# Four-layer graph network on one core: source histogram in the edge network instead of the GCN layer, bf16 one-hots with the step innermost, one-hots turned by bf16 products

### What is the reference?

```python
# layer 0: attention: gather k, v rows by src, score with q[dst], sum by dst
# layer 1 (GCN): gather x@W rows by src, scale, sum by dst
# layer 2 (edge network):
x = concat([node_features[src], node_features[dst], edge_features])
h = relu(x @ W1.T + b1)
messages = h @ W2.T + b2
agg = segment_sum(messages, dst)          # then a GRU cell with node_features
# layer 3:
out_deg = clip(segment_sum(ones, src), 1.0)      # the source histogram
in_deg  = clip(segment_sum(ones, dst), 1.0)
h = embeddings * (out_deg ** -0.5)[:, None]
out = segment_sum(h[src], dst) * (in_deg ** -0.5)[:, None]
```

### Which lines change?

The two source one-hots and their products leave layer 1's loop and go into layer 2's: VectorE makes them between the sum with the destination rows and the adding to `acc`, TensorE multiplies them before the messages are summed, and the histogram lies in bank 7 of PSUM. Layer 2's turned attributes then all go to bank 6. The destination one-hots of layers 1 and 3 and both source one-hots are compared from bf16 tables against a bf16 iota, with the step as the innermost of the output's dimensions, so the weights of a product are read with a stride of four elements. In layers 0 and 2 the one-hot stays f32, but the turn reads the upper 16 bits of each element as bf16, with a stride of two, and multiplies by a bf16 identity. The square root and the reciprocal of the degrees move behind layer 2, and set-up gains the bf16 iota, the bf16 identity and a second copy of the destination table.

```diff
-        ohp = oh[...].bitcast(BF16)[:, 0:R * U * P].rearrange("p (k u n) -> p k u n", k=R, u=U)
-        olo = oht[...].bitcast(BF16).rearrange("p (k u n) -> p k u n", k=R, u=U)
-        ohi = prod[...].bitcast(BF16)[:, 0:R * U * TILES].rearrange("p (k u n) -> p k u n", k=R, u=U)
+        ohp = oh[...].bitcast(BF16)[:, 0:R * U * P].rearrange("p (k n u) -> p k n u", k=R, u=U)
+        ohv = oh[...].bitcast(BF16).rearrange("p (k u n w) -> p k u n w", k=R, u=U, w=2)
+        spare = y[:, :, :].rearrange("p t d -> p (t d)").bitcast(BF16)
+        olo = spare[:, 0:R * U * P].rearrange("p (k n u) -> p k n u", k=R, u=U)
+        ohi = spare[:, R * U * P:R * U * (P + TILES)].rearrange("p (k n u) -> p k n u", k=R, u=U)
...
-        def one_hot(dve, n, i, k, extra=False):
+        def one_hot(dve, n, i, k):
...
+            if n in (0, 2):
                 ins = nc.vector.tensor_tensor(
+                    oh[:, kk, :, :], iota[:, :].unsqueeze(1).to_broadcast([P, U, P]),
+                    dloc[:, bass.ds(at, U)].unsqueeze(2).to_broadcast([P, U, P]), ALU.is_equal)
+            else:
+                ins = nc.vector.tensor_tensor(
+                    ohp[:, kk, :, :], iota4[:, :, :],
+                    dloc16[:, bass.ds(at, U)].unsqueeze(1).to_broadcast([P, P, U]), ALU.is_equal)
             ins.then_inc(L[n]["oh"], 1)
+
+        def source_one_hots(dve, i, k):
+
+            at = (i * R + k) * U
+            nc.vector.tensor_tensor(olo[:, k, :, :], iota4[:, :, :], slo[:, bass.ds(at, U)].unsqueeze(1).to_broadcast([P, P, U]), ALU.is_equal)
+            nc.vector.tensor_tensor(ohi[:, k, :, :], iota4[:, 0:TILES, :], shi[:, bass.ds(at, U)].unsqueeze(1).to_broadcast([P, TILES, U]),
+                                    ALU.is_equal).then_inc(s_srcs, 1)
...
-                    mm = nc.tensor.matmul(to, ohp[:, k, u, :], gatp[:, k, u, m * D:(m + 1) * D], ...
+                    mm = nc.tensor.matmul(to, ohp[:, k, :, u], gatp[:, k, u, m * D:(m + 1) * D], ...
...
         def turn_onehot(pe, n, at, kk, b):
             for u in range(U):
-                mm = nc.tensor.transpose(ps[:, b, u * P:(u + 1) * P], oh[:, kk, u, :], ident[:, :])
+                mm = nc.tensor.matmul(ps[:, b, u * P:(u + 1) * P], ohv[:, kk, u, :, 1], identb[:, :], start=True, stop=True)
...
             # TensorE, layer 1
-                    add_rows(pe, 1, i, k)
-                    for u in range(U):
-                        mm = nc.tensor.matmul(ps[:, HIST, 0:TILES], olo[:, k, u, :], ohi[:, k, u, :], start=False, stop=False, ...
-                    mm.then_inc(s["agg"], 1)
+                    add_rows(pe, 1, i, k).then_inc(s["agg"], 1)
...
             # TensorE, layer 2
-                    nc.tensor.transpose(ps[:, 7 - b, 0:P], att[:, k1, :, :], ident[:, :]).then_inc(s_atc, 1)
+                    nc.tensor.transpose(ps[:, 6, 0:P], att[:, k1, :, :], ident[:, :]).then_inc(s_atc, 1)
+                    pe.wait_ge(s_srcs, i * R + k + 1)
+                    for u in range(U):
+                        mm = nc.tensor.matmul(hist, olo[:, k, :, u], ohi[:, k, :, u], start=False, stop=False, skip_group_check=True)
+                    mm.then_inc(s_counted, 1)
                     sum_messages(pe, 2, i * R + k, (k - 1) % R, D)
...
             # VectorE, layer 1
-                    one_hot(dve, 1, i, k, True)
+                    one_hot(dve, 1, i, k)
...
             # VectorE, layer 2
                     v.tensor_tensor(prod[:, b, :]..., ps[:, 2 + b, 0:U * D]..., gat[:, k, :, 0:D], ALU.add).then_inc(s["used"], 1)
+                    dve.wait_ge(s_counted, g + 1)
+                    source_one_hots(dve, i, k)
                     accumulate(dve, 2, g, k, 2, places, D)
```

More of the change, by code:

```diff
@@ L95, in build_gnn @@
         dloc = sb("dloc", [P, SPAD])
+        dloc16, slo, shi = sb("dloc16", [P, SPAD], BF16), sb("slo", [P, SPAD], BF16), sb("shi", [P, SPAD], BF16)
         sidx = sb("sidx", [P, SPAD], I32)
-        slo, shi = sb("slo", [P, SPAD]), sb("shi", [P, SPAD])
         tpk = sb("tpk", [1, 2 + SPAD // U], I32)
@@ L114, in build_gnn @@
         gatp = gat[:, :, :, :].rearrange("p k u d -> p (k u d)").bitcast(BF16).rearrange("p (k u d) -> p k u d", k=R, u=U)
-        ohp = oh[:, :, :, :].rearrange("p k u n -> p (k u n)").bitcast(BF16)[:, 0:R * U * P].rearrange("p (k u n) -> p k u n", k=R, u=U)
-        olo = oht[:, :, :, :].rearrange("p a u n -> p (a u n)").bitcast(BF16).rearrange("p (k u n) -> p k u n", k=R, u=U)
-        ohi = prod[:, :, :].rearrange("p a n -> p (a n)").bitcast(BF16)[:, 0:R * U * TILES].rearrange("p (k u n) -> p k u n", k=R, u=U)
+        ohp = oh[:, :, :, :].rearrange("p k u n -> p (k u n)").bitcast(BF16)[:, 0:R * U * P].rearrange("p (k n u) -> p k n u", k=R, u=U)
+        ohv = oh[:, :, :, :].rearrange("p k u n -> p (k u n)").bitcast(BF16).rearrange("p (k u n w) -> p k u n w", k=R, u=U, w=2)
+        spare = y[:, :, :].rearrange("p t d -> p (t d)").bitcast(BF16)
+        olo = spare[:, 0:R * U * P].rearrange("p (k n u) -> p k n u", k=R, u=U)
+        ohi = spare[:, R * U * P:R * U * (P + TILES)].rearrange("p (k n u) -> p k n u", k=R, u=U)
         tiles_at = lambda at, width: gat[:, :, :, :].rearrange("p k u d -> p (k u d)")[:, at:at + GT * width].rearrange("p (t d) -> p t d", d=width)
@@ L126, in build_gnn @@
         zeros = sb("zeros", [P, U * W0])
-        zerob = sb("zerob", [P, P], BF16)
+        zerob, identb = sb("zerob", [P, P], BF16), sb("identb", [P, P], BF16)
+        iota4 = sb("iota4", [P, P, U], BF16)
         ones = sb("ones", [1, P])
@@ L172, in build_gnn @@
         SUM_BANKS = -(-TILES * D // 512)
-        HIST = SUM_BANKS
-        assert 512 % D == 0 and HIST < 8
+        hist = ps[:, 7, 0:TILES]
+        assert 512 % D == 0 and SUM_BANKS < 8
         zero16 = zeros[:, :].bitcast(BF16)[:, 0:512]
@@ L203, in build_gnn @@
         s_gates, s_gact = sem("gates_ready"), sem("gates_done")
-        s_hist = sem("sources_counted")
+        s_hist, s_srcs, s_counted = sem("sources_counted"), sem("source_onehots"), sem("source_group_counted")
         s_whole, s_part = sem("rows_to_split"), sem("rows_rounded")
@@ L342, in next_indices @@
             nc.scalar.copy(idx[:, k, :], sidx[:, bass.ds((i * R + k + R) * U, U)]).then_inc(L[n]["idx"], 1)
-        def one_hot(dve, n, i, k, extra=False):
+        def one_hot(dve, n, i, k):
             kk = k % R
             at = (i * R + k) * U
[L348 to L355, removed]
-                ins = nc.vector.tensor_tensor(
-                    ohi[:, kk, :, :], iota[:, 0:TILES].unsqueeze(1).to_broadcast([P, U, TILES]),
-                    shi[:, bass.ds(at, U)].unsqueeze(2).to_broadcast([P, U, TILES]), ALU.is_equal)
-            ins.then_inc(L[n]["oh"], 1)
+            if n in (0, 2):
+                ins = nc.vector.tensor_tensor(
+                    oh[:, kk, :, :], iota[:, :].unsqueeze(1).to_broadcast([P, U, P]),
[4 more added lines that the diff above has]
+                    dloc16[:, bass.ds(at, U)].unsqueeze(1).to_broadcast([P, P, U]), ALU.is_equal)
+            ins.then_inc(L[n]["oh"], 1)
+        def source_one_hots(dve, i, k):
[3 more added lines that the diff above has]
+                                    ALU.is_equal).then_inc(s_srcs, 1)
         def tile_of(eng, packed, u):
@@ L407, in add_rows @@
                 for m in range(PIECES):
-                    mm = nc.tensor.matmul(to, ohp[:, k, u, :], gatp[:, k, u, m * D:(m + 1) * D], start=False, stop=False,
+                    mm = nc.tensor.matmul(to, ohp[:, k, :, u], gatp[:, k, u, m * D:(m + 1) * D], start=False, stop=False,
                                           skip_group_check=True)
@@ L765, in copy_table @@
                     act.wait_ge(s_tabt, n + 1)
+                    if t == 1:
+                        nc.scalar.copy(dloc16[:, j * P:(j + m) * P], ps[:, n % 2, 0:m * P])
                     nc.scalar.copy(tables[t][:, j * P:(j + m) * P], ps[:, n % 2, 0:m * P]).then_inc(s_bcc, 1)
@@ L802, in _ @@
                     next_indices(act, 1, i, k)
-            root_of_degrees(slice(2, 3))
             root(0)
@@ L820, in _ @@
                     act.wait_ge(s_atc, i * R + k + 2 + R)
-                    nc.scalar.copy(attT[:, 1 - b, :], ps[:, 7 - b, 0:P]).then_inc(s["clip"], 1)
+                    nc.scalar.copy(attT[:, 1 - b, :], ps[:, 6, 0:P]).then_inc(s["clip"], 1)
                     act.wait_ge(s["used"], i * R + k + 5)
@@ L836, in tanhs @@
                 nc.scalar.activation(a, a, ACT.Tanh).then_inc(s_gact, 1)
+            root_of_degrees(slice(2, 3))
             proj_act(act, 4, 0)
@@ L915, in _ @@
             s = L[1]
-            nc.tensor.matmul(ps[:, HIST, 0:TILES], zerob[:, :], zerob[:, 0:TILES], start=True, stop=False, skip_group_check=True)
             whole_sums(pe, 1, True)
@@ L919, in _ @@
                 for k in range(R):
-                    add_rows(pe, 1, i, k)
-                    for u in range(U):
```

(23 more changed lines are left out.)

### Where does the old version spend its time?

How to read it: one execution, slowest core, us unless ns; L and a number is a source line. 1 busy time by engine, 2 the same in 40 slices (tenths; PEclk the granted TensorE clock), 3 DMA queues, 4 the chain that set the end, 5 groups by cost and what they waited for, 6 DMA issues and landing times.

```text
span 8745.6 us, 140721 instructions
## 1 busy us (share of the span) xinstructions
PE 5005.7 (57%) x29794; PEld 4311.8 (49%) x29799; DVE 2962.9 (34%) x7922; ACT 1326.2 (15%) x3996; POOL 6261.7 (72%) x6499
## 2 busy tenths in 40 slices
PE   6888888888422222222268898999884222222222
PEld 5888888887311111111158788888874111111111
DVE  5554454455433222323343333333332111111111
ACT  2222222222100000000012222222222000000000
POOL 4777777776377777777747777777772777777776
PEclk7555555555555555555556766666665555555555
DMA  2222222222111111111112222222210111111111
GB/s 65 65 65 65 65 65 64 65 65 58 28 38 38 37 37 37 37 37 38 38 34 39 39 40 39 39 39 39 39 36 24 39 39 39 39 40 39 39 39 43
DMA packets 482197, 387.84 MB, mean 44 GB/s; under 512 B 368642, under 2 KB 376581, under 8 KB 480547
## 3 DMA queue, kind: packets, MB, share of 16 engines
q0 software_dynamic: 207680, 319.84, 14.6%
q1 hardware_dynamic: 274499, 67.80, 3.8%
HBM read 375.87 MB, written 38.45 MB: 47 GB/s over the span
## 4 chain that ended last, share of the span: by engine, by line
DMA 37%; PE 18%; POOL 18%; issue 14%; DVE 9%; DVEq 3%; ACT 1%; POOLq 1%; ACTq 0%; SPq 0%
DMA gat<-rows,idx 26%; POOL gat L329 18%; PE ps L408 12%; DMA gat<-kv_rows,idx 10%; DVE acc L378 2%; DVEq L378 2%; DVE oh L349 2%; PE ps L446 2%; PE ps L277 2%; DVEq L367 1%; PE ps L462 1%; PE ps L922 1%; DVE sc L1160 1%; PE ps L474 1%; DVE prod L1239 1%
## 5 line engine op out<-in xcount | busy, mean ns | idle before, releaser
L329 POOL DMA_INDIRECT gat<-rows,idx x4848 | 4703.5, 970 | 1858.7 <-issue 1379.7
L408 PE MATMUL ps<-gat,oh 128*128 128x64 bf16 x9696 | 1056.7, 238 | 3079.1 <-DMA gat<-rows,idx 3073.6
L408 PEld LDWEIGHTS ps<-gat,oh 128*128 128x128 bf16 x9696 | 594.4, 117 | 3532.7 <-issue 3278.0
L349 DVE TENSOR_TENSOR oh<-iota,dloc 128x512 bf16<-128x512 f32 (+1 forms) x1618 | 1121.9, 694 | 3308.4 <-PE ps L408 1729.9
L329 POOL DMA_INDIRECT gat<-kv_rows,idx x1616 | 1529.9, 947 | 518.5 <-issue 438.2
L474 PEld LDWEIGHTS ps<-qy,oht 128*128 128x128 f32 x6464 | 1384.9, 303 | 58.1 <-issue 1.3
L474 PE MATMUL ps<-qy,oht 128*128 x6464 | 1371.3, 384 | 0.9 <-ACT oht L778 0.9
L446 PEld LDWEIGHTS ps<-msg,oh 128*128 128x128 f32 x6480 | 1340.8, 305 | 5.3 <-DVE msg L1138 2.8
L446 PE MATMUL ps<-msg,oh 128*128 128x69 f32 (+1 forms) x6480 | 1333.7, 378 | 5.0 <-DVE msg L1138 2.6
L462 PE MATMUL ps<-ident,oh 128*128 128x128 f32 x3240 | 825.8, 405 | 406.8 <-DVE oh L349 404.5
L342 ACT COPY idx<-sidx 128x4 int32 x1616 | 305.8, 189 | 4014.7 <-DMA gat<-rows,idx 4010.6
(11 more groups left out here) (207 smaller groups left out, 2283.6 us busy)
## 6 DMA issues: line engine op xcount, KB each, us to landing
gat<-rows,idx POOLq DMA_INDIRECT x4848, 2.4
att<-attr_s SPq DMA_DIRECT2D x1620, 16.0 KB
gat<-kv_rows,idx POOLq DMA_INDIRECT x1616, 2.5
attr_s<-in_edge_attr SPq DMA_DIRECT2D x100, 250.0 KB, 2.9
kv_rows<-stage SPq DMA_DIRECT2D x1, 1792.0 KB, 8.2
kv_rows<-stage SPq DMA_DIRECT2D x1, 1344.0 KB, 6.2
rows<-acc SPq DMA_DIRECT2D x1, 1344.0 KB, 6.3
rows<-qy SPq DMA_DIRECT2D x1, 1344.0 KB, 6.3
```

What stands on the lines that cost most here:

```text
L329: nc.gpsimd.indirect_dma_start(to[:, k, u, 0:width], None, table, bass.IndirectOffsetOnAxis(ap=idx[:, k, u:u + 1], axis=0)).then_inc(s["la ...
L349: ins = nc.vector.tensor_tensor(to[:, kk, :, :], iota[:, :].unsqueeze(1).to_broadcast([P, U, P]), dloc[:, bass.ds(at, U)].unsqueeze(2).to_ ...
L408: mm = nc.tensor.matmul(to, ohp[:, k, u, :], gatp[:, k, u, m * D:(m + 1) * D], start=False, stop=False, skip_group_check=True)
```

### How long did it take before?

| | before |
|---|---|
| time, median of 3 | 8769.67 us |
| profiled execution, its own time | 8748.47 us |
| its span | 8745.6 us |
| PE busy | 5005.7 us, 57% |
| DVE busy | 2962.9 us, 34% |
| ACT busy | 1326.2 us, 15% |
| POOL busy | 6261.7 us, 72% |
| L329 indirect DMAs of `rows` (layers 1, 2, 3) | 4848, mean 970 ns |
| L329 indirect DMAs of `kv_rows` (layer 0) | 1616, mean 947 ns |

### Did it help?

New time over old: 1.0225, so slower.

The changed kernel takes 8957.36 us (median of eight, 8946.77 to 8961.2) against 8761.49 us for the kernel before in the same rounds (median of eight). The ratio is 1.0225 with a 95% interval of 1.0211 to 1.0238: 2.25% slower, where 8680 us was forecast. Measured again beside the experiments, the kernel before took 8675.97 us and the changed one 8963.77 us, 1.033 (1.0313 to 1.0347); the changed kernel keeps its time within 0.1% from one chip to another, the kernel before differs by 1%.

What follows compares the result with a forecast made beforehand. The prediction took GpSimd's chain of indirect DMAs to set the pace wherever the change acts. Its terms summed as 8769.7 - 120 + 40 - 15 + 5 = 8680 us, with 8635 to 8765 us in 8 cases of 10.

Steps and rivals of the forecast that it cites:

- The step that failed: Layer 2: bf16 turn gives back the 23 us its DMAs lose, histogram products take part again; put at -15 us.
- 25 us (40 less 15): Layer 2: 40 us for the later destination one-hot covering DMA starts, less 15 us from the bf16 turn after histogram products.
- Layer 1, right in its mechanism: Layer 1: without source one-hots delaying indirect DMAs it runs like layer 3, 1.248 instead of 1.322 us each; 120 us saved.
- The one-hots in layer 2: Layer 2: both source one-hots together take 0.5 to 0.95 us and should be over before the next indirect DMA.
- The fear: Layer 2: the destination one-hot slides to 1.8 to 2.3 us and may cover a DMA start; 0.1 us a group, 40 us.
- The rival: Layer 2: full-length one-hots, destination one-hot hits an indirect DMA every group; 160 us, 8800 us total; chance of slower 0.08.
- Set-up and the later root: Set-up and the root of the degrees moved behind layer 2: some 5 us added together.

### Why was the prediction wrong?

**The main cause of the slowdown** is a new wait in the edge network, not the added work. The change lets TensorE multiply the source one-hots ahead of the message sum; VectorE makes them only after its sum with the destination rows, which itself waits for TensorE. In each of 404 groups TensorE thus passes its result to VectorE and stands until two one-hots (0.41 and 0.25 us) are done. Counting behind the message sum instead, with all the work of both engines kept, brought layer 2's group (four steps of 128 edges) from 5.80 to 5.05 us and the kernel from 8957 and 8964 us to 8669.6 us. With the wait kept and the products left out the group stayed at 5.65 us. Layer 2 up to the start of layer 3 took 2191.7 us without a histogram, 252.7 us more with the two one-hots and TensorE's wait for them, another 65.8 us with the products behind the wait, but only 18.6 us more for the whole histogram when TensorE need not stand still (in the loop alone 249, 60 and 18 us). The wait costs more than the 0.48 us that TensorE stands idle in a group: with the count behind the sum the group is 0.75 us shorter, as the products around the gap also follow each other sooner.

**It costs so much because TensorE is at its low clock.** The kernel before granted 0.67 in layer 2, a mean of stretches at 1.2 and at 2.4 GHz; the changed kernel 0.50 throughout, 1.2 GHz. There TensorE's round without a gap, 5.03 us with the count behind the sum, is already as long as the 4.99 us that GpSimd needs for its four indirect DMAs, so each 0.1 us of standing still is lost. With the f32 transposes put back in layer 2 and the wait kept, the clock was 0.67, the sum's eight products took 1.08 instead of 1.95 us in part of the groups, and the kernel took 8699 us. In all four kernels with the bf16 turn (five traces) the durations in layer 2 are those of the low clock, gap or no gap; with the f32 turn they were those of the high clock in part of the groups, and in fewer when the count stood behind the sum (0.57, 8737 us). That the bf16 turn went with the low clock is shown; what makes the clock rise is not. The Trainium skill's page "TensorE: Matmul & The Clock Gate", section "What's actually happening", describes a gate with just these two levels that activity releases. The two sizes of the same eight products, 1.00 and 1.81 us, agree with the two levels. That activity releases it is not borne out here: with the bf16 turn and the count behind the sum TensorE was busy in all 1600 us of the window inside layer 2 and stayed at the durations of the low level.

**The step that failed**: "Layer 2's DMAs lose only 23 us now ... the bf16 turn gives that back, and the histogram's products take part of it again: -15 us." It weighed TensorE's instructions as busy time and gave no term to the wait between the two engines, though the diff has TensorE wait for the source one-hots ahead of the message sum. Layer 2's stage came out 312 us longer, where 25 us (40 less 15) were forecast. It also took TensorE to have time to spare. In the trace of the kernel before, where the clock is low, one round of TensorE's reads:

```profile
4545.44 1.17 PE L942 MATMUL ps<-w_e,attT 128*128 128x256 f32 x2
...
4548.19 0.72 PEld L462 LDWEIGHTS ps<-ident,oh 128*128 128x128 f32 x4 [0.18 <-DVE oh L349]
...
4550.92 1.17 PE L942 MATMUL ps<-w_e,attT 128*128 128x256 f32 x2
```

From one `w_e` product to the next are 5.48 us, of which 0.18 were a wait for VectorE's one-hot: 5.30 us of work, more than GpSimd's 4.99, which groups at the high clock could make up for. With 0.43 us less for the bf16 turn and 0.20 more for the counting it comes to an estimated 5.07 us (5.03 measured with the count behind the sum), with nothing left for a wait.

**Layer 1, right in its mechanism.** The forecast was that layer 1 would run at layer 3's pace and save 120 us, since indirect DMAs that start during a source one-hot take 1.35 instead of 0.94 us. It runs at 1.248 us per indirect DMA, exactly layer 3's, and its stage is 107.3 us shorter. The 120 us came from a window that ended 12 us behind the layer's last indirect DMA, which started at 4427.02 us: from the first of them to the last they are 1.314 us apart, not 1.322, and 1616 x (1.314 - 1.248) is 107 us. The mean indirect DMA went from 1596.46 / 1581 = 1.010 to 1496.67 / 1587 = 0.943 us, 108 us over 1616 of them, which is all of it. Of 1574 indirect DMAs between 2350 and 4420 us of the trace before, 322 started while the first source one-hot ran; they took 1.27 us on average and hold 104 us of the excess over 0.943 us. TensorE's products with strided weights took hardly longer (mean 238 ns before, 240 after). The Trainium skill's page "SBUF — State Buffer", section "SBUF: two separate sides", says that a VectorE instruction with two SBUF inputs and a GpSimd instruction that reads SBUF lock each other out for the whole of the one that starts first. The longer indirect DMAs, and their end with the source one-hots, agree with it; the other direction does not show, as in layer 2 of the changed kernel 288 source one-hots of 128x512 that started while an indirect DMA ran took 416 ns and 102 others 415 ns.

**The one-hots in layer 2, nearly right.** They were put at 0.5 to 0.95 us together and took 0.41 + 0.25 = 0.66. The fear was for the indirect DMAs that the later destination one-hot would meet, 40 us. It met more of them, 371 of 1563 instead of 141 of 1552, and their mean in layer 2 rose from 0.958 to 0.970 us, about 20 us over 1616, but GpSimd was often waiting there anyway. The rival, that all this adds up to 160 us of collisions, had the right side for the wrong reason: with VectorE's work all kept and only the count moved, the kernel took 8669.6 us.

**Set-up and the later root**, put at 5 us together: set-up and layer 0 are 2.2 us longer. The root of the degrees now falls between layer 2's last indirect DMA and layer 3's first, a stretch that grew from 165.7 to 187.1 us. But it was 162.7 to 187.1 us in the seven traces of kernels that have the root there, so what the root adds is not shown.

Left open is how much the change gains in layer 1 on other chips. The 107 us are from the pair of traces above; where the kernel before took 8676 to 8693 us it was not traced. There the kernel with the count behind the sum, whose layer 2 is within 6 us of the kernel before's, was only 23 us faster than it (8669.6 against 8692.6 us), so the gain in layer 1 may be far smaller than 107 us there.

### What carries over to other kernels?

Work moved into a loop is priced by where it stands in each engine's order, not by its duration: before placing it, write down who hands what to whom within one round, and put the consumer where its input has long been ready (here one position later in TensorE's queue was worth about 290 us). Where two engines are within a few per cent of setting the pace, less work on TensorE can go with a lower granted clock (0.50 instead of 0.67 here) and leave it no faster; read durations at both clock levels and take the longer ones for the sum.

### What did the runs show of the hardware?

- A compare of 128x512 took 692 to 703 ns on average with f32 tables and an f32 or bf16 result, and 415 to 430 ns with all three in bf16 and the innermost dimension dense. The Trainium skill's page "VectorE: DVE Perf Modes", section "The perf-mode tier table (the rule you actually need)", gives `tensor_tensor` about twice the rate in bf16 for operands in SBUF; the traces show 1.6 to 1.7 times for these compares.
- Four bf16 products that turn a 128x512 one-hot by reading every second 16-bit word as weights took 0.42 us at the low clock, from the first start to the next product's, where four f32 transposes took 0.85 us.
- In layer 2 of the changed kernel the indirect DMAs that started while a VectorE sum with one input in PSUM ran (266 of them) took 0.945 us, as long as the others; those that started while the 128x512 compare of two SBUF inputs ran (371) took 1.040 us.
- The granted clock can be recorded wrongly: two traces show 1.00 through layer 2 while the products of the message sum average 408 and 425 ns each, as in traces that read 0.50. The Trainium skill's page "TensorE: Matmul & The Clock Gate", section "Seeing it yourself", warns that these records have been observed to be unreliable; the durations are the check.
- Adding 0.43 us of low-clock TensorE work to each group (the f32 turn) made the kernel 2 to 3% faster (1.0006 of the kernel before instead of 1.0225 and 1.033); it went with a clock of 0.67 instead of 0.50 in layer 2.
